# Two linear layers with a residual: the first pair of batches as eight plain block products

### What is the reference?

```python
# x (128, 128, 1024); weights (8, 128, 128); W (1024, 1024); A (8, 16, 1024); Bm (8, 1024, 16)
w = weights[subjects]; b = bias[subjects]
x = x + (einsum('bct,bcd->bdt', x, w) + b[:, :, None])
H = einsum('btd,od->bto', x, W)
xa = einsum('btd,brd->btr', x, A[adapter_idx])
delta = einsum('btr,bor->bto', xa, Bm[adapter_idx]) * scalings[adapter_idx]
out = x + (H + delta)
```

### Which lines change?

The first pair is no longer made by the seven products but by eight plain block products with B11, B21, B12 and B22, in this order, each block with both batches. W^T is loaded in ten transfers instead of four (B11 by quarters, the others by halves). T1 to T4 are made during the first pair and the beginning of the second, and T1, T2, T3 and T4 are first used by the second pair. The indices and A of the first pair are loaded in ScalarE's queue. Before the first product, TensorE runs 26 matmuls whose result is overwritten. The second pair has bodies of its own on every engine (first_body); the loops begin at the third pair.

```diff
+    M_B11, M_B21, M_B12, M_B22, M_T1, M_T2, M_T3, M_T4 = range(8)
+    MOVING = [M_B11, M_T1, M_T2, M_B21, M_T3, M_B22, M_T4]
+    CLASSIC = [(0, 0, 0, M_B11, X, True), (4, 1, 0, M_B11, Z, True), (3, 0, 1, M_B21, X, False), (6, 1, 1, M_B21, Z, False),
+               (0, 0, 0, M_B12, Y, True), (4, 1, 0, M_B12, W, True), (3, 0, 1, M_B22, Y, False), (6, 1, 1, M_B22, W, False)]
+    WARM = 26
...
+            load_x(0, E_)
+            load_w(M_B11)
+            load_x(1, O_)
+            load_w(M_B21)
+            load_w(M_B12)
+            load_w(M_B22)
...
+            act.dma_start(index[0:1, 1, :], adapter).then_inc(index_loaded, 16)
+            act.wait_ge(index_loaded, 32)
+            for p in range(2):
+                a = act.value_load(index[0:1, 1, p:p + 1], min_val=0, max_val=ADAPTERS - 1)
+                act.dma_start(a_raw[:, 2 * p:2 * p + 2].rearrange("p h k r -> p (h k r)"),
...
+            for h in range(2):
+                dve.wait_ge(w_lo[M_T1], 2)
+                make_t(1, B11, B22, B11, h)
+            dve.wait_ge(t_ready[0], 2)
+            for h in range(2):
+                make_t(2, B12, B12, B22, h)
...
+            pe.wait_ge(cleared, 3)
+            for _ in range(WARM):
+                nc.tensor.matmul(OUT[:, 0, 0:2 * D], y[:, 0, :], zt[:, :, :].rearrange("p a d -> p (a d)"), start=True, stop=True)
+            for q, (place, p, h, m, chain, first) in enumerate(CLASSIC):
+                if q < 4:
+
+                    pe.wait_ge(x_lo, q + 1)
+                if m == M_B21:
+                    pe.wait_ge(a_lo, 1)
+                for k in range(KC):
+                    pe.wait_ge(w_lo[m], k + 1 if m == M_B11 else k // 2 + 1)
+                    if (q, k) == (0, 0):
+                        pe.wait_ge(slots_lo, 1)
+                    first_chunk(q, k)
+                if q == 3:
+                    column_sums(M_B11, 0, start=True)
+                    column_sums(M_B21, 0)
...
+                if q == 5:
+                    column_sums(M_B12, 1, start=True)
+                if q == 6:
+                    column_sums(M_B22, 1)
...
-            body(1)
+            first_body()
             with pe.Fori(2, PAIRS) as j:
```

More of the change, by code:

```diff
@@ L116, in conditional_residual @@
         b_loaded = [sem(f"b_loaded{p}") for p in range(2)]
-        w_loaded = [sem(f"w_loaded{i}") for i in range(4)]
+        w_loaded = [[sem(f"w_loaded{m}_{h}") for h in range(KC if m == M_B11 else 2)] for m in range(4)]
         raw_a_loaded = sem("raw_a_loaded")
@@ L131, in conditional_residual @@
         t_ready = [sem(f"t{i}_ready") for i in range(1, 5)]
-        w_hi = sem("w_hi")
-        w_lo = sem("w_lo")
+        w_hi = [sem(f"w_hi{m}") for m in range(8)]
+        w_lo = [sem(f"w_lo{m}") for m in range(8)]
         bias_hi = sem("bias_hi")
@@ L194, in conditional_residual, with pieces_of, steps_of @@
         STATIONARY = [A11, S1, S2, A12, A21, S4, A22]
+        u2, u4, c12 = kept[:, 0, :], kept[:, 1, :], kept[:, 2, :]
+        raw_a = flat(kept[:, 0:2, :])
         a_sums = c12[:, 3 * D:4 * D]
[L199 to L211, removed]
+        v_high = raw_ab[0:ADAPTERS, :]
+        v_low = flat(kept[0:ADAPTERS, 0:2, :])
+        b_parts = plain(xs[:, 1:3].rearrange("p i a k c -> p i (a k c)"))
+        left = raw_left[:, 0:2 * KC * HALF].rearrange("p (h k n) -> p h k n", h=2, k=KC)
+        B11, B12, B21, B22 = left[:, 0], left[:, 1], raw_21, raw_22
+        SOURCE = {M_B11: B11, M_B21: B21, M_B12: B12, M_B22: B22, M_T1: B11, M_T2: B11, M_T3: B12, M_T4: B21}
+        HOME = {M_B11: (w_first, 2 * RANK), M_B21: (w_second, 2 * RANK), M_B12: (w_narrow[:, 1], 0), M_B22: (w_narrow[:, 2], 0),
+                M_T1: (w_narrow[:, 0], 0), M_T2: (w_narrow[:, 1], 0), M_T3: (w_wide[:, 0], RANK), M_T4: (w_wide[:, 1], RANK)}
+        def pieces_of(m, part):
+            t, gap = HOME[m]
+            if gap == 0:
+                return [(t[:, :, part, :], 0, HALF)]
+            return [(t[:, :, part, 0:Q], 0, Q), (t[:, :, part, Q + gap:HALF + gap], Q, Q)]
+        def steps_of(m):
+            return [slice(k, k + 1) for k in range(KC)] if m == M_B11 else [slice(0, 2), slice(2, 4)]
         def first_slots(part):
@@ L272, in next_x, with load_w @@
             def next_x(j, p):
-                sp.wait_ge(x_lo, N * (j - 1) + (N - 1 + p))
+                sp.wait_ge(x_lo, N * (j - 1) + (N - 1 + p) - 3)
                 load_x(2 * j + p, p)
-            sp.dma_start(index[0:1, 0, :], subject).then_inc(index_loaded, 16)
-            sp.dma_start(index[0:1, 1, :], adapter).then_inc(index_loaded, 16)
+            def load_w(m):
+                rows, cols = {M_B11: (0, 0), M_B21: (KC, 0), M_B12: (0, HALF), M_B22: (KC, HALF)}[m]
+                for n, ks in enumerate(steps_of(m)):
+                    sp.dma_start(SOURCE[m][:, ks, :], wt[rows + ks.start:rows + ks.stop, :, cols:cols + HALF].rearrange("k p o -> p k o")).then_inc(w_loaded[m][n], 16)
@@ L284, in _ @@
+            sp.dma_start(raw_ab[:, :], bt).then_inc(raw_b_loaded, 16)
+            for a in range(ADAPTERS):
+                sp.dma_start(s_col[RANK * a:RANK * (a + 1), :], scale[:, a:a + 1].to_broadcast([RANK, 1])).then_inc(s_loaded, 16)
             sp.dma_start(c12[0:SUBJECTS, 0:D], bias.rearrange("d s -> s d"), allow_slow_non_contiguous=True).then_inc(bias_loaded, 16)
             sp.wait_ge(index_loaded, 32)
-            load_a(0)
-            sp.dma_start(raw_ab[:, :], at.rearrange("p a k r -> p (a k r)")).then_inc(raw_a_loaded, 16)
@@ L288, in _ @@
[L288 to L291, removed]
-            load_n(0)
+            load_n(0)
+            sp.wait_ge(x_lo, 3)
+            load_x(2, E_)
+            sp.wait_ge(x_lo, 4)
@@ L293, in _ @@
+            load_x(3, O_)
+            sp.wait_ge(a_lo, 1)
+            load_a(1)
             sp.wait_ge(bias_lo, 1)
@@ L312, in _, with first_body @@
             sp.wait_ge(bias_kept, 48)
+            sp.wait_ge(b_cleared, 1)
             load_b(0, E_)
             load_b(0, O_)
-            next_x(2, E_)
+            def first_body():
+                next_x(2, E_)
+                next_x(2, O_)
+                sp.wait_ge(late_lo, 2)
+                load_a(2)
+                sp.wait_ge(n_lo, 2)
+                load_n(1)
+                for p in range(2):
+                    sp.wait_ge(out_done, 2 * p + 2)
+                    load_b(1, p)
+                    store(0, p)
+                next_x(3, E_)
             def body(j, more=True):
@@ L327, in body @@
                     store(j - 1, p)
-            with sp.Fori(1, PAIRS - 2) as j:
+            first_body()
+            with sp.Fori(2, PAIRS - 2) as j:
                 body(j)
@@ L399, in _, with make_t4 @@
             low_n(0, 1)
-            pool.wait_ge(w_lo, 2 * N)
-            nc.gpsimd.memset(plain(b_now[:, :, :]), 0.0).then_inc(b_cleared, 1)
-            low_a(1)
+            pool.wait_ge(a_hi, 3)
+            nc.gpsimd.tensor_tensor(first_slots(LO), FIRST_RAW, plain(first_slots(HI)), ALU.subtract)
+            nc.gpsimd.tensor_tensor(second_slot(LO), a_raw[:, 1], plain(second_slot(HI)), ALU.subtract).then_inc(a_lo, 1)
+            first_low_late(0)
+            def make_t4(h):
+                pool.wait_ge(t_ready[1], h + 1)
+                nc.gpsimd.tensor_tensor(B21[:, 2 * h:2 * h + 2], B21[:, 2 * h:2 * h + 2], B11[:, 2 * h:2 * h + 2], ALU.subtract).then_inc(t_ready[3], 1)
+            pool.wait_ge(w_lo[M_B21], 2)
+            make_t4(0)
+            pool.wait_ge(w_lo[M_B22], 2)
+            pool.wait_ge(t_ready[1], 2)
+            pool.wait_ge(t_ready[2], 2)
+            nc.gpsimd.memset(plain(b_now[:, :, :]), 0.0).then_inc(b_cleared, 1)
+            make_t4(1)
+            first_low_late(1)
+            add_identity(1)
+            low_n(1, 0)
+            low_n(1, 1)
+            low_a(2)
             def body(j, more=True):
@@ L410, in body @@
                     low_a(j + 1)
-            with pool.Fori(1, PAIRS - 1) as j:
+            with pool.Fori(2, PAIRS - 1) as j:
                 body(j)
@@ L431, in high_x, with first_high_x @@
                 copy(xs[:, i, HI], STATIONARY[i]).then_inc(x_hi, 1)
[L433 to L450, removed]
+            def first_high_x(place, p, h):
+                act.wait_ge(x_loaded[p], 16)
+                copy(xs[:, place, HI], x_raw[:, p, h]).then_inc(x_hi, 1)
@@ new lines, in high_w @@
+            def high_w(m, steps=None):
+                for n, ks in enumerate(steps_of(m)):
+                    if steps is not None and n not in steps:
+                        continue
+                    if m in (M_B11, M_B22):
+                        act.wait_ge(diag_added, n + 1 if m == M_B11 else KC + 2 * n + 2)
+                    elif m in (M_B21, M_B12):
+                        act.wait_ge(w_loaded[m][n], 16)
+                    elif m == M_T4:
+                        act.wait_ge(t_ready[3], 2)
+                        act.wait_ge(w_lo[M_T3], 2)
+                    else:
```

(190 more changed lines are left out.)

309 lines of the change are left out of this document (139 added, 170 removed).

### What did one profiled run look like?

The page is one execution under the profiler, slowest core; times in us unless marked ns, Lnnn a source line. Parts: engine busy times, 40 slices in busy tenths (PEclk is TensorE's granted clock), DMA queues, the critical chain, the costliest instruction groups (busy, mean ns, idle before and its releaser), DMA issues.

```text
span 1597.1 us, 35263 instructions
## 1 busy us (share of the span) xinstructions
PE 1556.6 (97%) x9662; PEld 1406.1 (88%) x9662; DVE 995.4 (62%) x1764; ACT 748.4 (47%) x1755; POOL 266.7 (17%) x471
## 2 busy tenths in 40 slices
PE   4699999999999999999999999999999999999998
PEld 4488988988988988988988988988988988989987
DVE  7655656656656656666666666666666666666663
ACT  4344444444444444444444444444444444444443
POOL 4111111111111111111111111111111111111110
PEclk9899999999999999999999999999999999999999
DMA  4243333333333333333333333333333333333332
GB/s 165 70 137 122 123 124 116 124 122 118 125 120 120 125 120 119 126 120 119 126 120 119 126 120 119 126 119 119 125 121 119 123 122 120 122 122 121 119 126 83
DMA packets 95735, 192.91 MB, mean 121 GB/s; under 512 B 18619, under 2 KB 51797, under 8 KB 95725
## 3 DMA queue, kind: packets, MB, share of 16 engines
q1 hardware_dynamic: 95724, 192.80, 34.8%
HBM read 124.46 MB, written 68.27 MB: 121 GB/s over the span
## 4 chain that ended last, share of the span: by engine, by line
PE 95%; DVE 2%; DMA 1%; issue 1%; ACT 0%; SPq 0%; POOL 0%; DVEq 0%; POOLq 0%
PE bank L809 80%; PE bank L848 11%; PE bank L850 4%; PE bank L842 1%; DVE w_wide L606 0%; DVE raw_w L606 0%; DMA raw_w<-wt_dram 0%; DVE w_narrow L606 0%; DVE xs L606 0%; DMA scratch_v<-b_now 0%; DVE u L609 0%; DVE w_first L606 0%; DVE s_raw L606 0%; SPq L263 0%; PE bank L902 0%
## 5 line engine op out<-in xcount | busy, mean ns | idle before, releaser
L809 PEld LDWEIGHTS bank<-w_wide,xs 128*128 128x128 f32 x4608 | 581.1, 189 | 21.0 <-DVE xs L606 8.0
L809 PE MATMUL bank<-w_wide,xs 128*128 128x272 f32 (+1 forms) x4608 | 589.1, 284 | 9.1 <-DVE xs L606 7.5
L809 PE MATMUL bank<-w_narrow,xs 128*128 128x512 f32 x2304 | 586.1, 394 | 4.5 <-DVE w_narrow L606 4.5
L809 PEld LDWEIGHTS bank<-w_narrow,xs 128*128 128x128 f32 x2304 | 431.7, 189 | 97.7 <-issue 4.5
L609 DVE TENSOR_TENSOR u<-bank,u 128x512 f32<-128x512 f32 x192 | 132.1, 688 | 182.7 <-PE bank L809 182.7
L809 PE MATMUL bank<-w_first,xs 128*128 128x288 f32 (+1 forms) x1536 | 213.7, 291 | 15.7 <-POOL w_wide L357 15.7
L848 PE MATMUL bank<-g,n_now 128*128 128x512 f32 x768 | 219.9, 394 | 0.6 <-DVE zt L609 0.6
L809 PEld LDWEIGHTS bank<-w_first,xs 128*128 128x128 f32 x1536 | 202.9, 191 | 15.6 <-issue 15.6
L606 DVE TENSOR_TENSOR xs<-x_raw,xs 128x512 fp32r<-128x512 f32 x256 | 184.9, 722 | 9.5 <-ACT xs L419 3.9
L419 ACT ACTIVATE o_sb<-bank 128x512 f32<-128x512 f32 x256 | 151.4, 592 | 34.0 <-PE bank L850 30.3
L848 PEld LDWEIGHTS bank<-g,n_now 128*128 128x128 f32 x768 | 140.0, 188 | 30.1 <-DVE zt L609 1.0
(11 more groups left out here) (71 smaller groups left out, 926.6 us busy)
## 6 DMA issues: line engine op xcount, KB each, us to landing
x_raw<-xt_dram SPq DMA_DIRECT2D x128, 512.0 KB, 3.2
out_dram<-o_sb SPq DMA_DIRECT2D x128, 512.0 KB, 2.6
b_now<-scratch_b SPq DMA_DIRECT2D x512, 64.0 KB
a_raw<-at_dram SPq DMA_DIRECT2D x128, 64.0 KB, 2.1
n_raw<-w_dram SPq DMA_DIRECT2D x128, 64.0 KB, 1.9
raw_w<-wt_dram SPq DMA_DIRECT2D x4, 1024.0 KB, 6.9
b_now<-scratch_v SPq DMA_DIRECT2D x128, 12.0 KB
zt<-scratch_bias SPq DMA_DIRECT2D x128, 1.5 KB
```

What stands on the lines that cost most here:

```text
L809: last = nc.tensor.matmul(to, xs[:, i, a, k, :], moving, start=(FIRST[i] and k == 0 and n == 0), stop=(k == KC - 1 and n == 2), skip_group ...
```

### How fast was the old version?

| What | Value |
|---|---|
| Time, median of 3 runs | 1599.22 us (1598.88 to 1599.41) |
| Profiled execution, its own time | 1599.05 us |
| Its span in the profile | 1597.1 us |
| TensorE matmul busy | 1556.6 us (97%) |
| VectorE busy | 995.4 us (62%) |
| ScalarE busy | 748.4 us (47%) |
| GpSimd busy | 266.7 us (17%) |
| TensorE busy in the first 100 us | 64.87 us |
| Chain that ended last, share of TensorE | 95% |

### What happened to the run time?

Faster: a run takes 1.1% less time than it did.

| | before | after |
|---|---|---|
| Time, median of 5 runs | 1599.22 us (1598.88 to 1600.47) | 1582.14 us (1581.48 to 1583.66) |
| Ratio, with its 95% interval | 1 | 0.9893 (0.9882 to 0.9904) |
| Span of the profiled execution | 1597.1 us | 1579.9 us |
| TensorE busy in the first 100 us | 64.87 us | 81.28 us |
| TensorE's waits in the first 110 to 130 us | 35.3 us | 18.7 us |

The kernel became 17.1 us faster. The gain has two parts. The third pair starts 13.5 us sooner, and the loop behind it, whose matmuls are the same, takes 0.06 us less for each pair, 61 x 0.06 = 3.7 us in all.

A forecast was written before the change was run, and what follows sets the result against it. TensorE was taken to bound the kernel outside the start. First pair done at 44.5 us, plus 24.0 and 5 for the second, starts the third at 73.5 instead of 99.8: 26 us gained, 1573 us, range 1564 to 1584.

The forecast's parts named there:

- the first pair: Start of kernel: eight block products, column sums, product for v and weights in flight, put at 35.5 us together.
- the eight products: First pair: products of 24 pieces, about 2.9 us each, about 23 us for all eight.
- column sums: First pair: four sums stay, 32 passes of 0.23 us, about 7.5 us.
- the product for v: First pair: a small product on TensorE, taking near 2 us.
- 3 us for weights in flight: Start up to the end of the first pair: 3 us added for weights still in flight, bringing 41.5 to 44.5 us.
- the first product at 9 us, with the first quarter of B11: Start of kernel: TensorE's first product begins at 9 us, once the first quarter of B11 is there.
- 5 us for all that the second pair meets: Second pair: 5 us allowed beyond its 24.0 us, for T2 to T4 and the DRAM round trip of B and v.
- its way to the slow side: Second pair: VectorE's order makes TensorE wait over 30 us, ending near 1604 us; slower by over 0.2% had chance 0.04.
- I expect nothing there: Loop from the third pair on: matmuls are kept, so no change from 24.0 us a pair.

### Why the prediction held for the whole and missed in three of its steps

The prediction said 1573 us, 26 us gained, range 1564 to 1584; measured were 1582.14 us, 17.1 us gained. The time lies inside the range, near its slow end. Two steps missed to the slow side by 13.2 us together, the first pair was 0.5 us shorter than said, and a step of the loop missed to the fast side by 3.7 us.

**The main cause of the gain: the first pair needs no combined block any more, so TensorE works while these blocks are made.** The third pair started at 99.6 us in the kernel before and starts at 86.2 us now, 13.5 us of the 17.1. The two traces show these parts. In the kernel before, TensorE waited 15.7 us for its first operands and then another 19.6 us in five places of the first two pairs. In the kernel after, the first product starts at 12.8 us, 2.9 us sooner, and the later waits come to 11.7 us, 7.9 us less. Of these 7.9 us, 6.2 are the waits for combined blocks (4.5 and 1.7 us), which are gone, and 2.6 are the waits for v and for the trip through DRAM, which went from 2.4 and 3.5 to 1.2 and 2.1 us. The largest wait did not go away: TensorE stood 7.5 us before the first pair's seventh product until VectorE had added the block sum C22, and now stands 8.2 us before the second pair's seventh product for the same addition. (For the kernel after a run shows it, told below; for the kernel before it is read from the timeline, where C22 was added from 57.98 us and the product began at 58.76 us.) A wait of 0.2 us between the first matmuls is new.

The clock adds to the gain. TensorE worked about 21 us at 1.2 GHz before the third pair in the kernel before and about 9 us in the kernel after (12.8 to 17.2 and 81.1 to 85.5 us). In the kernel before, the record of the granted clock has 31.2 to 34.6, 58.8 to 61.9, 68.8 to 72.2 and 76.7 to 82.4 us of TensorE's work at that level. It begins only at 21.0 us; that the clock was low from 15.7 us on is seen in the first 24 matmuls, which took 5.62 us where 24 of nearly the same size took 3.07 us at the full clock. Half of such time is lost, so some 6 us come back. The extra product costs 2.9 us. As an estimate, 2.9 + 7.9 + 6 - 2.9 = 13.9 us, against 13.5 us measured.

What no run split is how much of this belongs to the eight products and how much to W^T landing in ten pieces and to T3 made on VectorE instead of GpSimd; the account above is read from the two traces. Two other parts of the change brought nothing: A through ScalarE's queue, put alone into the kernel before, left it at 1599.38 against 1599.33 us, and the kernel after without its 26 matmuls took 1582.25 us.

**Right in the sum, partly by luck: the first pair.** The prediction put the first pair, with its column sums, the product for v and 3 us for weights in flight, at 35.5 us. It ran from 12.8 to about 47.8 us, 35.0 us. The column sums (7.5 us) and the product for v (about 2 us) came as said. The eight products took 25.5 us instead of 23, of which 2.2 us are lost to the half clock from 12.8 to 17.2 us, and in place of 3 us for weights in flight TensorE waited 0.2 us. The two errors nearly cancel. It said rightly that the raw blocks come fast enough for TensorE.

**Missed: the first product at 9 us, with the first quarter of B11.** It started at 12.8 us, 3.8 us later. The prediction looked at W^T alone. The first product also needs A in its slots, and A is two transfers behind one another: the index landed 2.72 us after its issue, and A took another 5.70 us to land, with a DMA share of 0.79 in the first 10 us and 1.04 in the next, most of it x and W^T. The Trainium skill, "DMA: Bandwidth & Descriptors", section "Issuing engines are not separate DMA queues", says that transfers run on the same 16 DMA engines and interleave, whichever engine issued them. The trace agrees: A in ScalarE's queue took 5.70 us beside W^T, where the transfers of A had a median of 2.1 us in the kernel before. The Trainium skill, "SBUF — State Buffer", section "The DMA setup-cost knee", puts the fixed cost of a transfer at about 2 us; the 2.72 us for an index of half a kilobyte is near that. With A taken from fixed adapters, so that neither its load nor ScalarE waits for an index, the first product started at 8.3 us and the kernel took 1576.99 us, 5.2 us less. That is more than the 4.5 us by which the first product moved, because the clock then did not fall at the front: TensorE had been idle from 7.3 to 12.8 us in the kernel after, and the clock was at 1.2 GHz from 10.4 to 17.2 us.

**Missed: 5 us for all that the second pair meets.** The prediction allowed 24 us for the second pair and 5 us for T2 to T4 and the trip of B and v through DRAM. From 47.8 to 86.2 us it was 38.4 us, 9.4 us more. No wait for T2, T3 or T4 shows, and the trip cost 2.1 us. What cost was one wait of 8.2 us, from 72.9 to 81.1 us. The clock fell during it and was at 1.2 GHz from 75.2 to 85.5 us, so that the 4.4 us of work behind the wait cost 2.2 us more. TensorE's last product of the second pair may only start when VectorE has added C22. That addition stood in VectorE's order behind ten operations, eight of them on the x of the third pair, and this x had landed only at 72.8 us, because its buffer was held until VectorE had split the x of the second pair, behind T3 and T4. With C22 alone moved ahead of them the product started at 73.7 instead of 81.1 us with no wait at all. The prediction had named VectorE's order in the second pair as its way to the slow side, by making TensorE wait over 30 us for T3, T4 and the trip through DRAM; the engine and its order were the right place, but the wait was 8.2 us, and for C22. The same wait stood in the trace of the kernel before, 7.5 us in the first pair, and the prediction did not carry it over. The profile put both waits down to a split of x, the operation that stood before C22 on VectorE.

Of these 8.2 us only 3.3 us came off with C22 early, and the kernel took 1580.56 us: TensorE then waited 1.70 us and 3.28 us for y and 1.34 us for A of the third pair. With the last two splits of the second pair's x moved ahead of T4 as well, another 0.7 us came off, although the third pair's x was there by about 67.6 us: VectorE stood idle for 4.63 us in front of C22 with the sums of that x waiting behind it. So the order of VectorE's work set the next limits too. An order with these sums ahead of C22 was not run, and how much of the shortfall would be left by it is open.

**Missed: "I expect nothing there", of the loop.** A pair went from 23.993 to 23.933 us, by the places of one piece of 75 matmuls over 61 pairs in both kernels. That is 3.7 us, a fifth of the gain, and it hid part of the shortfall of 12.7 us at the third pair, which was luck. It lies in matmuls of 512 columns in the second and third product of a pair, 1.39 to 1.37 us for six. The cause is open. The kernel before with its tiles of weights and x placed in another order kept 23.994 us, and the kernel after with 26 fewer matmuls ahead of the loop kept 23.933 us, so neither the place of those tiles, as tried, nor these 26 matmuls set it. The loop's waits ask for other counts; that was not tried alone.

### What carries over to other kernels?

When a stage stops waiting for one operand, list all the operands of its first instruction, also the small ones: here it was A behind an index that held the first product, and not W^T, which is far larger. When work moves from one stage to the next, look in the trace of the kernel before for waits that will move with it (here 7.5 us for C22), read the in-order list of the engine that serves both stages, and ask at each operation that TensorE needs which operation ahead of it waits for a transfer. Ask also what stands behind an operation that is moved forward: here C22, moved early, held up sums whose x was already there. A plain product that needs no preparation can be worth its extra matmuls at the start of a kernel, where the wide engine stands idle and its clock falls.

### What did the runs show that was not expected?

- 26 matmuls ahead of the first product brought nothing (1582.25 us without, 1582.14 us with). They ended at 7.3 us, the clock was at full from 7.0 us, where its record begins, and at half from 10.4 us, and the first product came at 12.8 us. They were over too early for the work they were to serve.
- With the same matmuls in the same order and no wait in either loop, matmuls of 512 columns took 232 ns in one kernel and 228 ns in the other (1.39 / 6 and 1.37 / 6 us), 0.06 us for a pair of 24 us.
- The releaser that the profile names for a wait on several semaphores can be the operation just before the true one on the same engine (a split of x at 79.58 us for C22 at 80.31 us). That it was C22 is shown by the run that moved it.
